# First attention by units of a head pair and half of its queries

**Trace summary.** The page is one execution under the profiler, slowest core; times in us unless marked ns, Lnnn a source line. Parts: engine busy times, 40 slices in busy tenths (PEclk is TensorE's granted clock), DMA queues, the critical chain, the costliest instruction groups (busy, mean ns, idle before and its releaser), DMA issues.

```text
span 564.3 us, 6592 instructions; the slowest of 8 cores (557.9 to 564.3 us)
## 1 busy us (share of the span) xinstructions
PE 496.6 (88%) x2144; PEld 273.9 (49%) x2144; DVE 397.3 (70%) x823; ACT 267.9 (47%) x470; POOL 191.1 (34%) x279
## 2 busy tenths in 40 slices
PE   0699999999999999999949988789985668899996
PEld 0565534544445555534536666555833554444432
DVE  2559899999988988823198989630794577876502
ACT  1211355666799877677612331423561042245552
POOL 3520133555567777775421000322012554000000
PEclk9999999999999999999979998799998778599998
DMA  7835140212203030050000000000003205511000
GB/s 177 258 52 101 29 142 7 53 21 38 42 16 58 0 64 15 1 206 0 1 0 2 0 2 0 0 1 0 2 0 95 53 1 127 125 38 47 1 28 11
DMA packets 15986, 25.59 MB, mean 45 GB/s; under 512 B 7712, under 2 KB 11328, under 8 KB 15696
## 3 DMA queue, kind: packets, MB, share of 16 engines
q1 hardware_dynamic: 15776, 25.08, 18.3%
q0 software_dynamic: 176, 0.10, 0.1%
HBM read 12.53 MB, written 1.57 MB: 25 GB/s over the span
## 4 chain that ended last, share of the span: by engine, by line
PE 69%; DVE 19%; issue 5%; DMA 4%; ACT 2%; POOL 1%; SPq 0%; POOLq 0%; DVEq 0%
PE psA L580 25%; PE psO L580 22%; PE psB L580 16%; DVE q_t L418 2%; DVE masked_sink L1120 2%; DVE maxes_e L1488 2%; DMA wmod<-in_wmod 2%; DVE max_clear L1123 2%; DVE mid L1318 1%; DMA yT<-u_scratch 1%; DVE sp_l L1422 1%; PE psA L1739 1%; PE psA L1636 1%; DVE stats L1235 1%; DVE x L1232 1%
## 5 line engine op out<-in xcount | busy, mean ns | idle before, releaser
L580 PE MATMUL psA<-k_slot,q_slot 96*128 96x512 f32 x256 | 108.0, 445 | 1.8 <-DVE max_all L1120 0.9
L926 ACT ACTIVATE probs<-psB 128x512 f32<-128x512 f32 x161 | 91.3, 600 | 35.7 <-PE psB L580 35.2
L1120 DVE CUSTOM_DVE_ANT_0 masked_sink<-psA,mask_qk,max_clear 128x512 bf16<-128x512 f32 x128 | 90.6, 742 | 0.2
L1123 DVE TENSOR_REDUCE max_clear<-psA 128x1 f32<-128x512 f32 x128 | 84.3, 683 | 9.0 <-PE psA L580 8.6
L580 PEld LDWEIGHTS psA<-k_slot,q_slot 96*128 96x128 f32 x256 | 47.5, 190 | 61.0 <-DVE max_all L1120 38.2
L580 PE MATMUL psO<-probs,v_mem 128*17 128x512 f32 x512 | 67.4, 598 | 0.9 <-POOL probs L783 0.9
L580 PE MATMUL psB<-q_slot,k_slot 97*128 97x512 f32 x161 | 64.1, 405 | 0.0
L926 ACT ACTIVATE probs<-psO 128x512 f32<-128x512 f32 x79 | 47.4, 600 | 17.8 <-PE psO L580 17.5
L782 POOL TENSOR_SCALAR probs<-probs 128x256 f32<-128x256 f32 x64 | 25.6, 401 | 79.1 <-ACT probs L926 78.9
L1036 ACT ACTIVATE probs_e<-psB 128x512 f32<-128x512 f32 x56 | 30.7, 594 | 44.3 <-PE psB L580 44.1
L1488 DVE TENSOR_REDUCE maxes_e<-psA 128x1 f32<-128x512 f32 x64 | 40.1, 682 | 15.6 <-PE psA L580 15.4
(11 more groups left out here) (280 smaller groups left out, 829.3 us busy)
## 6 DMA issues: line engine op xcount, KB each, us to landing
w_late<-in_w_late SPq DMA_DIRECT2D x1, 2816.0 KB, 11.7
k_slot<-split_kH SPq DMA_DIRECT2D x32, 64.0 KB, 2.3
q_slot<-split_qH SPq DMA_DIRECT2D x32, 64.0 KB, 2.3
k_e_slot<-split_e_kH SPq DMA_DIRECT2D x16, 128.0 KB, 2.3
wmod<-in_wmod SPq DMA_DIRECT2D x1, 1536.0 KB, 16.5
x<-in_x SPq DMA_DIRECT2D x4, 256.0 KB, 8.9
wmod<-in_wmod SPq DMA_DIRECT2D x1, 1024.0 KB, 13.1
k_slot<-split_kL SPq DMA_DIRECT2D x16, 64.0 KB, 2.3
```

What stands on the lines that cost most here:

```text
L580: return nc.tensor.matmul(o, l, r, start=first, stop=last, **kw)
L926: exp_done.on(act.activation(probs[group % 2][:, j, :], pair_bank(u)[1], ACT.Exp))
L1120: ins = dve.tensor_tensor_reduce(masked_sink[r % 2][:], item_bank(k), mask_qk[:, HALF - P - c:2 * HALF - P - c], 1.0, clear, ALU.add, ALU. ...
L1123: ins = dve.reduce_max(clear, item_bank(k), AX.X)
```

**Old kernel.**

| what | value |
| --- | --- |
| time, median of 3 runs | 565.44 us |
| time of the profiled execution | 566.43 us |
| its span (slowest core) | 564.3 us |
| spans of the eight cores | 557.9 to 564.3 us |
| TensorE (PE) busy | 496.6 us, 88% |
| VectorE (DVE) busy | 397.3 us, 70% |
| ScalarE (ACT) busy | 267.9 us, 47% |
| GpSimd (POOL) busy | 191.1 us, 34% |
| chain that ended last | PE 69%, DVE 19%, issue 5%, DMA 4% |

**Reference program.**

```python
h = _layernorm(x, axis=-1) * (1 + ca) + sa
x = x + ga * _L0_attn_ref(h, ...)        # 16 heads of 16 features
h = _layernorm(x, axis=-1) * (1 + cb) + sb
x = x + gb * _L0_ffn_ref(h, ...)         # fp4 blocks of 16, gate and up, silu, down
...
def _L0_attn_ref(...):                   # on each piece of 256 tokens in the reference's shape
    scores = jnp.einsum('bhqd,bhkd->bhqk', q, k) * attn_scale[0]
    mask = (idx[None, :] > idx[:, None]) & same_block      # inside a block of 64
    scores = jnp.where(mask[None, None], -jnp.inf, scores)
    w = jax.nn.softmax(scores, axis=-1)
    out = jnp.einsum('bhqk,bhkd->bhqd', w, v)
    return out @ Wo.T + bo
```

**Modification.** Work in the first attention is cut in units of a pair and half of its queries (16 units of 16 maxima and 16 scores, 8 key tiles x 2 heads). Each unit has its own row of maxima and its own DMA for it, its own sums, their copy and their division. The four column tiles of the values are now two parities of the key tile times two heads, and a matmul against a 0/1 matrix `fold` (two identities one above the other) both turns them and adds the parities. A unit begins with the key tiles of its own half of the queries, so all diagonal blocks stand in the first two of its four groups. The last three units' sums go through a spare half bank or the sums' own; the output projection of token tiles 0 to 3 is issued inside the last unit; the division of the last unit stands in VectorE's order after the FFN head's first work. The five-bank rotation of the scores at the end is dropped, and the twelve transposed weight chunks come one a step, all in the last pair.

```diff
     PAIRS = H0 // 2
+    UNITS = 2 * PAIRS
...
-    MAXES = 2 * NT * 2
+    UNIT_STEPS = 2 * NT
+    GROUPS = UNIT_STEPS // QUAD
+    COLUMNS = NT
+    MAXES = 2 * NT
     ITEMS = MAXES + 1
...
-    DEN_STEP, BACK_STEPS = 11, (15, 19)
+    DEN_STEP, BACK_STEPS = 9, (12, 15)
+    RING_UNITS = UNITS - 3
...
+        lead = min(self.LEAD, self.START + (self.LEAD - self.START) * (unit * self.UNIT_STEPS + step + 1) // self.STEPS)
+        return min(self.ITEMS * self.UNITS, self.ITEMS * (unit + 1) + lead + self.ITEMS * (step + 1) // self.UNIT_STEPS)
...
     def head_of(self, step):
 
-        kt = step // QUAD
-        return kt, step % QUAD // 2 ^ kt // (NT // 2), step % 2
+        half, at = divmod(step, self.UNIT_STEPS)
+        return (at // 2 + half * NT // 2) % NT, half, step % 2
...
-        CHUNK_STEP = {divmod(FIVE_BANKS + 4 + 2 * i, s0.STEPS): i for i in range(len(CHUNKS))}
+        CHUNK_STEP = {(LAST, 6 + i): i for i in range(len(CHUNKS))}
+        SPARE_STEPS = {(LAST, s0.DEN_STEP): LAST_UNIT - 2}
...
+                fold_set.on(pool.tensor_tensor(fold[:], ident[:, 0:2 * CS], ident[:, 2 * CS:4 * CS], ALU.add))
...
-                def mask_probs(p, kt):
...
+                def mask_probs(group):
+
+                    for odd in range(2):
+                        c = (2 * group + odd) % (NT // 2) * P
+                        diagonal = probs[group % 2][:, 2 * odd:2 * odd + 2, c:c + P]
+                        pool.wait_ge(exp_done.sem, exp_done.at(group * QUAD + 2 * odd + 2))
+                        own(pool.tensor_scalar(diagonal, diagonal, FINITE, 0.0, ALU.min, ALU.max))
+                        probs_masked.on(pool.tensor_tensor(diagonal, diagonal, bc(keep_kq[:], 2), ALU.mult))
...
-                        mask_probs(p, kt)
+                        if kt % s0.GROUPS < s0.GROUPS // 2:
+                            mask_probs(p * NT + kt)
...
-                        if step == 4 and p:
-                            copy_out(p - 1)
+                        if step % s0.UNIT_STEPS == 4 and u > s0.UNIT_STEPS:
+                            copy_out(u // s0.UNIT_STEPS - 1)
...
+                dve.wait_ge(den_ps.sem, den_ps.at(3))
+                out_ready.on(normalise_unit(LAST_UNIT, SUMS))
...
-                        ins = pe.transpose(bank[:, c * P:(c + 1) * P], osum[:, c * P:(c + 1) * P], ident[:])
+                        ins = mm(bank[:, c * 2 * CS:(c + 1) * 2 * CS], osum[:, c * P:(c + 1) * P], fold[:], True, True)
...
-                        _, half, side = s0.head_of(kt * QUAD + j)
-                        c = CS * s0.group_of(half, side)
-                        ins = mm(SUMS[c:c + HD0 + 1], v_aug[:, kt, 2 * p + side, :], probs[group % 2][:, j, :],
-                                 kt == 0, kt == NT - 1, tile_position=(0, c))
+                        kt, _, side = s0.head_of(unit % 2 * s0.UNIT_STEPS + at * QUAD + j)
+                        c = CS * j
+                        ins = mm(SUMS[c:c + HD0 + 1], v_aug[:, kt, unit // 2 * 2 + side, :], probs[group % 2][:, j, :],
+                                 at == 0, at == s0.GROUPS - 1, tile_position=(0, c))
...
+                def end_first_half(step):
+
+                    if step == s0.UNIT_STEPS + s0.DEN_STEP:
+                        pe.wait_ge(out_ready.sem, out_ready.at(1))
+                        den_ps.on(turn_sums(LAST_UNIT - 1, SPARE))
...
+                        out_first(0, [0])
+                    elif step == s0.UNIT_STEPS + s0.DEN_STEP + 2:
+                        pe.wait_ge(out_ready.sem, out_ready.at(2))
+                        pe.wait_ge(w_ready.sem, w_ready.at(len(CHUNKS)))
+                        attn_turned.on(turn_attn(1, 0, BACK_BANKS[0]))
+                        out_first(2, [0])
+                    elif step == s0.UNIT_STEPS + s0.DEN_STEP + 5:
+                        pe.wait_ge(attn_ready.sem, attn_ready.at(1))
+                        out_first(0, [1])
+                        branch_ps.on(out_first(1, range(NF)))
+                    elif step == s0.UNIT_STEPS + s0.DEN_STEP + 6:
+                        out_first(2, [1])
+                        branch_ps.on(out_first(3, range(NF)))
```

More of the change, by code:

```diff
@@ L80, with maxes_by, extra @@
     TURN_DELAY = 5
-    DEN_STEP, BACK_STEPS = 11, (15, 19)
+    DEN_STEP, BACK_STEPS = 9, (12, 15)
+    RING_UNITS = UNITS - 3
     Q_PARTS, K_PARTS = "HHL", "HLH"
     def maxes(self):
[L86 to L99, removed]
+        late = lambda u, i: u * self.MAXES + (i + self.TURN_DELAY + 0.5 if u and i == self.MAXES else i)
+        return sorted(((u, i) for u in range(self.UNITS) for i in range(self.ITEMS)), key=lambda ui: late(*ui))
+    def maxes_by(self, unit, step):
+        lead = min(self.LEAD, self.START + (self.LEAD - self.START) * (unit * self.UNIT_STEPS + step + 1) // self.STEPS)
+        return min(self.ITEMS * self.UNITS, self.ITEMS * (unit + 1) + lead + self.ITEMS * (step + 1) // self.UNIT_STEPS)
+    def extra(self, unit, step):
+        if 0 < unit <= self.RING_UNITS and step == self.DEN_STEP:
+            return [(unit - 1, self.DEN)]
+        if unit == self.UNITS // NF and step in self.BACK_STEPS:
+            return [(unit - 1, self.BACK + self.BACK_STEPS.index(step))]
         return []
@@ L107, in stream, with max_of @@
             for step in range(self.STEPS):
-                items += self.extra(p, step)
-                items += maxes[sum(r <= self.MAXES for _, r in items):self.maxes_by(p, step)]
+                unit, at = 2 * p + step // self.UNIT_STEPS, step % self.UNIT_STEPS
+                items += self.extra(unit, at)
+                items += maxes[sum(r <= self.MAXES for _, r in items):self.maxes_by(unit, at)]
                 upto[p, step] = len(items)
         return items, upto
-    def max_of(self, item):
-        side, i = divmod(item, 2 * NT)
-        t = i // QUAD * 2 + i % 2
+    def max_of(self, unit, item):
+        side, i = divmod(item, NT)
+        t = unit % 2 * NT // 2 + i // QUAD * 2 + i % 2
         diagonal = i % QUAD // 2
-        return side, t, t // (NT // 2) ^ 1 ^ diagonal, diagonal
+        return side, t, unit % 2 ^ 1 ^ diagonal, diagonal
     def head_of(self, step):
-        kt = step // QUAD
-        return kt, step % QUAD // 2 ^ kt // (NT // 2), step % 2
-    def group_of(self, half, side):
-        return 2 * half + side
+        half, at = divmod(step, self.UNIT_STEPS)
+        return (at // 2 + half * NT // 2) % NT, half, step % 2
 class ExpertPairs:
@@ L211, in build @@
         round_from = sb("round_from", [P, 1])
+        fold = sb("fold", [P, 2 * CS])
         gain_bias = sb("gain_bias", [P, D])
@@ L237, in build @@
         HL0 = {n: sb_in(r0, f"split0_{n}", [P, T], F32R) for n in ("qH", "qL", "kH", "kL")}
-        q_slot, k_slot = ([sb_in(r0, f"{n}_slot{s}", [P, 2, T], F32R) for s in range(Pairs.SLOTS)] for n in "qk")
+        k_slot = [sb_in(r0, f"k_slot{s}", [P, 2, T], F32R) for s in range(Pairs.SLOTS)]
+        q_slot = [sb_in(r0, f"q_slot{s}", [P, 2, 2, HALF], F32R) for s in range(Pairs.SLOTS)]
         w_nat = {n: sb_in(r0, f"nat_{n}", [P, w]) for n, w in nat_cols.items()}
@@ L244, in build @@
         osum = sb_in(r0, "osum", [P, HALF])
-        max_clear = sb_in(r0, "max_clear", [P, 2, 2 * NT])
-        max_all = sb_in(r0, "max_all", [P, 2, 2 * NT])
+        max_clear = sb_in(r0, "max_clear", [P, 2, NT])
+        max_all = sb_in(r0, "max_all", [P, 2, NT])
         masked_sink = [sb_in(r0, f"masked_sink{s}", [P, HALF], BF16) for s in range(2)]
-        max_row = [sb_in(r0, f"max_row{s}", [2 * NT, P], F32R) for s in range(2)]
-        rden = sb_in(r0, "rden", [P, HALF // P * QUAD])
+        max_row = [sb_in(r0, f"max_row{s}", [NT, P], F32R) for s in range(2)]
+        rden = sb_in(r0, "rden", [P, HALF // P * 2])
         r0.close()
@@ L353, in build @@
         STREAM, ITEMS_BY = s0.stream()
-        item_of = lambda p, r: STREAM.index((p, r)) + 1
+        item_of = lambda unit, r: STREAM.index((unit, r)) + 1
         proj_ps, high, low = sig("proj_ps"), sig("high"), sig("low")
@@ L620, in pair_stacks, with unit_row @@
                                 for i in (i for i, part in enumerate(parts) if part == level):
[L621 to L628, removed]
+                                    rows = stack[i * HD0:(i + 1) * HD0]
+                                    dst = rows[:, side, :].rearrange("p (h c) -> p h c", h=2) if name == "k" else rows[:, :, side, :]
+                                    pair_in[p][side].on(sp.dma_start(dst.bitcast(F32), HL[name + level][src:src + HD0, :].rearrange("p (h c) -> p h c", h=2).bitcast(F32)))
+                def unit_row(unit):
+                    sp.wait_ge(max_taken.sem, max_taken.at(item_of(unit, s0.MAXES)))
+                    row_in.on(sp.dma_start(q_slot[unit // 2 % s0.SLOTS][s0.MAX_ROW:s0.MAX_ROW + 1, unit % 2, :, :].rearrange("o s (t p) -> o (s t) p", p=P).bitcast(F32),
+                                           max_row[unit % 2][:].bitcast(F32)))
```

(70 more changed lines are left out.)

128 lines of the change are left out of this document (48 added, 80 removed).

**Forecast.** VectorE and TensorE, full together through most of the first attention, were taken to set the pace, either of them; -6, -8 and +2 us summed to -12 us, giving 553 us, range 545 to 562.

**Outcome.** Run time went up by 1.8%.

The kernel became slower: over executions in which no die ran at a lowered TensorE clock (the others are left out here and below, save that the kernel with the folding issued twice has its profile from one, and is read on cores at full clock in the first attention), the ratio to the kernel before is 1.0179, 95% interval 1.0138 to 1.0221. That is about 575.2 us against 565.4 us. I had forecast 553 us.

A forecast was written before the change was run, and what follows sets the result against it.

The forecast's parts named there:

- the costs: In the units of the first attention: eight more row transposes, reciprocals, copies and foldings, about 0.25 us a unit, +2 us.
- The earlier start: Ahead of the loop: scores start after 17 items of the maxima's stream instead of 33; half of about 11.4 us, -6 us.
- The tail: From last scores to FFN, 10.7 us: VectorE starts its head about when the last score is issued, -8 us.
- The shift carries on: In the FFN: a chain of VectorE from its head, so an earlier start there shifts all that follows.
- The strongest way to the other side: First two groups of each unit: TensorE waits 1.7 us for GpSimd's maskings, 27 us in all, about 580 us; slower by over 2%: 0.08.

**Why the prediction was wrong.**

The main cause of the slower kernel is work that the change adds to TensorE in the loop, from the first to the last score, where TensorE is already full. The sums of a unit are turned and folded by matmuls against a 0/1 matrix, each of which runs as two, 1.1 us busy a unit, and there are 16 units where 8 pairs had four transposes of 0.66 us each time: 16.3 us busy instead of 5.3, and 4.4 instead of 2.2 us for the transposed rows of maxima. That is 13.2 us of busy time; without what lies under neighbouring matmuls, and between the first and the last score, it is 10.7 us of the 18.7 us by which that stretch grew on cores at full clock (203.5 to 222.2 us). Another 6.5 us there are work that only moved into the stretch, and 1.3 us are waits. With each pair's sums turned by fourteen transposes instead of four and its row of maxima turned twice, 9.5 us busy, and nothing else of the change, the old kernel took 575.99 instead of 566.11 us: the loop passes such work on about one to one.

**The step that failed: the costs, +2 us.** The prediction priced eight more row transposes, reciprocals, copies and foldings at 0.25 us a unit. It took TensorE and VectorE for two full engines of which either sets the pace, but TensorE was busy 78.62 and 80.00 us in the two stretches of 80 us that it read, and VectorE 78.22 and 70.68 us. It never priced the foldings on the engine that was full in both. TensorE paid 10.7 us in the loop, about 0.7 us a unit. The diff showed both halves: a transpose replaced by a matmul of 32-bit operands, and one turning a unit where there was one a pair. With four transposes in place of the folding matmuls, which leaves out the adding of the two parities, first to last score took 217.5 instead of 222.2 us; with the folding issued twice it took 234.7 us.

The Trainium skill, in Perfetto Trace Analysis, section Optimizing Tensor Performance, Transposes, asks that a logical transpose use the transpose and not a standard matmul. The trace agrees: 0.66 us for four transposes, 1.1 us for the four matmuls, though these write half as many columns. The skill's FP8 and Floating Point Precision, section TensorE Precision Notes, has four passes through the array for a true 32-bit product. This trace shows two matmul records for each; how many passes a record makes, no run here shows.

**The earlier start, -6 us.** The size was about right where it arises: from the first maximum to the first score 28.7 us became 21.9 us, 5.3 us of it at equal clock and 1.5 us because a fall of TensorE's clock (0.91 between 40 and 60 us on six of eight cores) did not come after the change. I took half of the 11.4 us as a gain for the whole kernel, but part is repaid in the loop. A lead that is 16 maxima shorter leaves 16 more to be issued while scores run, 4.3 us of TensorE. Unit 13, which had only two, went from 11.1 us to 12.9 us even with the plain transposes, 1.8 us, since some of them fell into time that TensorE had waited; two more fell into unit 14, 0.5 us; and unit 0 grew by 0.9 us of waiting. At equal clock the start's net is nearer 2 us, an estimate from these differences.

**The tail, -8 us.** VectorE did begin the FFN's head right behind the last score, 0.4 us after it. But the stretch to be won was 8.8 us and not the 10.7 us of the prediction, which took a score at 269.94 us for the last; that one starts at 271.88 us. And from the last score to the FFN's first matmul only 4.6 us were gained (20.7 to 16.1), because VectorE's instructions stand in a fixed order with the last unit's division after the first steps of the head: it waits 2.90 us there for TensorE's folding. The work that was moved did not vanish either: inside the last unit it takes 2.0 us (11.8 us with it, 9.8 us without). With the projection moved back behind the loop the kernel took 575.93 and 576.02 us, no different from the change. So the overlap, forecast at 8 us, is worth some 1.5 us (3.5 us lost behind the last score, 2.0 us won ahead of it). "The shift carries on" was right: from the FFN to the end both kernels take about the same, 271.0 and 272.1 us.

**Not foreseen: the last two units, +6.5 us at full clock** (21.6 to 28.1). The projection and its turning take 2.2 us of TensorE there, and two foldings in place of one turning 1.3 us. TensorE waits 1.3 us more, mainly for the last row of maxima, which now comes in unit 14; the scores take 0.7 us more, the weight chunks, some of which stood in unit 13, 0.6 us, and two maxima 0.5 us. Packing the chunks one a step costs 1.2 us of it all: spread over every second step the two units took 26.9 us and the kernel 573.75 us. The scores now rotate through three banks there instead of five, and that was not tried. Half of the cores lose another 1.4 us, as their clock falls in unit 14.

**The strongest way to the other side** was GpSimd's masks in pairs of groups, 27 us of waiting. It did not happen: between 75 and 265 us TensorE waited for a mask once, for 0.4 us. The kernel did come out on the other side, by a way that the prediction had in hand as a cost term and sized at 2 us. With a quarter of the folding left, which leaves out three quarters of the attention's output, TensorE waited 1.8 us for masks in eight units: it is a limit that may stand behind this one. Taking 10.0 us of foldings away shortened the loop by 6.6 us (1.7 us for a row of maxima that came late left out), where the transposes, 6.8 us less than the foldings, had shortened it by 4.7.

The range ended at 562 us. It was drawn around a sum with a cost term of 2 us, and could not hold a kernel whose new work in the loop was 10.7 us.

**What to carry to other kernels.**

When a loop is bound by one engine, write down for each instruction that the diff adds which engine runs it and how many records it makes, and price it there first; a cut in smaller units multiplies everything that is done once a unit. A turning that also adds is no free fusion: as a 32-bit matmul it ran here as two, and four of them cost 1.1 us where four transposes cost 0.66.

Work started earlier on an engine with a fixed order helps only up to the next instruction in that order which waits for the old end; look at what stands behind it. A shorter lead at the start of a pipeline is paid back partly at its end, as the stage without that work gets shorter: here 16 maxima went from ahead of the loop into it. And before medians over cores are subtracted, look whether the clock was the same on all of them.

**What the runs showed of the hardware.**

A matmul of 32-bit operands with 64 columns took two MATMUL records of 275 ns and two weight loads of 192 ns, one record every 0.12 us; a 128-column transpose took one record of 273 ns and a weight load of 141 ns. In the repeated transposes of the old kernel the busy time was about 0.12 us each (12.2 us for 98), less than the 0.16 us (4.6 us for 28) of the same instruction in groups of four: a record overlaps the next one, and a longer row pays that tail once.

In the loop, TensorE at full granted clock passed on most of every added microsecond: with 8.4 us more from start to start the loop took 7.8 us more, and with 12.9 us more, 11.2 us.

The granted clock fell for single cores and short times, in executions that were otherwise even. Behind the 1.4 us wait in unit 14 it fell on four of eight cores of the changed kernel, and eight value matmuls in a row took 1.91 us on such a core where they took 1.05 us on another. Unit 14 took 17.6 us instead of 16.2 or 16.3 us. Before the first score it fell on six of eight cores of the kernel before, behind sixteen matmuls of one column, and cost 1.4 to 1.5 us. What decides which cores it takes, no run shows.
